# Packed expert numbers, weight loads on another queue and moved scatters in a state-space and mixture-of-experts layer

### What is the reference?

```python
x = x + layernorm(attn(layernorm(x), ...))            # selective scan, 16 states, 256 channels
flat = layernorm(x).reshape(B * T, D)
scores = softmax(flat @ router_w.T + router_bias)
topk_scores, topk_idx = top_k(scores, 4)              # then normalised to a sum of 1
h = silu(einsum('nd,ehd->neh', flat, gate_w)) * einsum('nd,ehd->neh', flat, up_w)
expert_out = einsum('neh,edh->ned', h, down_w)
out = (take(expert_out, topk_idx) * topk_scores).sum(1)
out = out + silu(flat @ sgate_w.T) * (flat @ sup_w.T) @ sdown_w.T    # shared expert
return x + layernorm(out)
```

### What does the change do?

The four expert numbers of a group are clamped, shifted to fields of five bits and summed to one integer on VectorE, and TensorE loads one register for a group, behind the second gate and up product of the group ahead; a shift and a mask on TensorE's sequencer make a column offset from it at each of the eight products that use it. The sums of the last unit's states come ahead of the transposes of the unit before it, and the output projection ahead of that unit's logits. The expert and shared weights are loaded from ScalarE's queue, the shared ones first, in place of SyncE's. Nine units instead of ten are scattered in the first block, and the stage loads that follow move to the second. The places at which VectorE adds the gathered rows change. Cut to its core:

```diff
 ROUTE_CHUNK = 10
-SCATTERED_IN_SCAN = 10
+SCATTERED_IN_SCAN = 9
 EARLY = (13, 14, 15)
...
 EPS = 1e-5
+FIELD, FIELD_BITS = 7, 5
 EXP_LN = "natural_log_exp_and_others"
...
     c_dram = nc.dram_tensor("c_scratch", (UNITS * NQ, QN * UT), F32, kind="Internal").ap()
-    te_dram = nc.dram_tensor("te_scratch", (ALL_GROUPS * GT + GT,), I32, kind="Internal").ap()
+    te_dram = nc.dram_tensor("te_scratch", (ALL_GROUPS,), I32, kind="Internal").ap()
...
             iei, ief = msb("iei", [P, NE], I32), msb("ief", [P, NE])
-            gi, gf = msb("gi", [P, 1], I32), msb("gf", [P, 1])
+            gi, gf = msb("gi", [P, GT], I32), msb("gf", [P, GT])
+            field = msb("field", [P, GT])
             ones32 = msb("ones32", [P, NE])
...
             cnti, cnts, cntf = msb("cnti", [P, NE], I32), msb("cnts", [P, NE], I32), msb("cntf", [P, NE])
-            ends, base, before = msb("ends", [P, NE]), msb("base", [P, NE]), msb("before", [P, NE])
-            tef, tei = msb("tef", [P, 1]), msb("tei", [P, 1], I32)
+            ends, base = msb("ends", [P, NE]), msb("base", [P, NE])
+            tef, tep, tei = msb("tef", [P, GT]), msb("tep", [P, 1]), msb("tei", [P, 1], I32)
...
                     with nc.allow_non_contiguous_dma(reason="a few hundred integers"):
-                        sp.dma_start(te_dram[FIRST_GROUP[q] * GT:FIRST_GROUP[q] * GT + PART_TILES[q]].rearrange("(p o) -> p o", o=1),
-                                     tei[0:PART_TILES[q], :]).then_inc(s_teo, 16)
+                        sp.dma_start(te_dram[FIRST_GROUP[q]:FIRST_GROUP[q] + GROUPS[q]].rearrange("(p o) -> p o", o=1),
+                                     tei[0:GROUPS[q], :]).then_inc(s_teo, 16)
...
                     body(n)
-                    if n == UNITS:
-                        sp.wait_ge(s_sum, UNITS * NCH)
-                        sp.dma_start(WGU, gate_upT).then_inc(s_ew, 16)
-                        sp.dma_start(WD, downT).then_inc(s_ew, 16)
-                        for dst, src in ((sgw, sgateT), (suw, supT), (sdw, sdownT.rearrange("(m p) d -> p m d", p=P))):
-                            sp.dma_start(dst, src).then_inc(s_sw, 16)
                 sp.wait_ge(s_lgst, 16 * UNITS)
...
                 sp.wait_ge(s_stx, 16 * UNITS)
-                for v in (SCATTERED_IN_SCAN, SCATTERED_IN_SCAN + 1):
-                    load_stage(sp, v)
                 sp.wait_ge(s_stT, 16 * UNITS)
...
                 sum_states(UNITS - 1, 13)
+                sum_states(UNITS - 1, 14)
+                sum_states(UNITS - 1, 15)
                 transposed2(UNITS - 2)
-                sum_states(UNITS - 1, 14)
+                out_proj(UNITS - 1)
                 logits(UNITS - 2)
-                sum_states(UNITS - 1, 15)
-                out_proj(UNITS - 1)
                 transposed2(UNITS - 1)
...
                 copy_xn2T(UNITS - 2)
+                act.wait_ge(s_sum, UNITS * NCH)
+                for dst, src in ((sgw, sgateT), (suw, supT), (sdw, sdownT.rearrange("(m p) d -> p m d", p=P))):
+                    act.dma_start(dst, src).then_inc(s_sw, 16)
+                act.dma_start(WGU, gate_upT).then_inc(s_ew, 16)
+                act.dma_start(WD, downT).then_inc(s_ew, 16)
                 copy_out(UNITS - 1)
...
                 pool.iota(iei[:], pattern=[[1, NE]], base=0, channel_multiplier=0).then_inc(s_iota, 1)
-                pool.iota(gi[:], pattern=[[1, 1]], base=0, channel_multiplier=P).then_inc(s_iota, 1)
+                pool.iota(gi[:], pattern=[[P, GT]], base=0, channel_multiplier=GT * P).then_inc(s_iota, 1)
                 pool.wait_ge(s_sel, 16)
...
                     step(dve.tensor_tensor_scan(ends[:], ones32[:], cntf[:], 0.0, ALU.mult, ALU.add))
-                    dve.tensor_tensor(before[:], ends[:], gf[:].to_broadcast([P, NE]), ALU.is_le)
+                    before = prod[:].rearrange("p k j e -> p (k j e)")[:, 0:GT * NE].rearrange("p (t e) -> p t e", t=GT)
+                    dve.tensor_tensor(before, ends[:].unsqueeze(1).to_broadcast([P, GT, NE]),
+                                      gf[:].unsqueeze(2).to_broadcast([P, GT, NE]), ALU.is_le)
                     step(dve.tensor_tensor(base[:], ends[:], cntf[:], ALU.subtract))
-                    dve.tensor_reduce(tef[:], before[:], AX.X, ALU.add)
+                    dve.tensor_reduce(tef[:], before, AX.X, ALU.add)
                     step(dve.tensor_tensor(upto, upto, base[:].unsqueeze(2).to_broadcast([P, NE, T]), ALU.add))
+                    step(dve.scalar_tensor_tensor(out=tef[:], in0=tef[:], scalar=float(NE - 1), in1=field[:],
+                                                  op0=ALU.min, op1=ALU.mult))
+                    step(dve.tensor_reduce(tep[:], tef[:], AX.X, ALU.add))
                     if q > 0:
                         dve.wait_ge(s_teo, 16 * q)
-                    dve.tensor_scalar(tei[:], tef[:], float(NE - 1), None, ALU.min).then_inc(s_te, 1)
+                    dve.tensor_copy(tei[:], tep[:]).then_inc(s_te, 1)
                     dve.wait_ge(s_pr, q + 1)
...
                 dve.memset(ones32[:], 1.0)
+                for j in range(GT):
+                    dve.memset(field[:, j:j + 1], float(1 << FIELD + FIELD_BITS * j))
                 dve.wait_ge(s_fo, 16)
...
-                return 35 + 6 * v - (1 if PART_OF[v] else 0)
+                return 39 + 57 * v // 10
...
-                return 1 if v == ADDED_IN_GROUPS else 8 + 15 * (v - ADDED_IN_GROUPS - 1) // 2
+                return 1 if v == ADDED_IN_GROUPS else 9 + 15 * (v - ADDED_IN_GROUPS - 1) // 2
...
                     load_turned(n)
+                for v in (SCATTERED_IN_SCAN, SCATTERED_IN_SCAN + 1):
+                    load_stage(sp, v)
                 for g in range(NX):
...
             def _(pe):
-                def expert(g, j):
-                    at = g * GT + j
+                def experts(g):
+
+                    most = (NE - 1) * sum(1 << FIELD + FIELD_BITS * j for j in range(GT))
                     return nc.values_load_multi_w_load_instructions(
-                        te_dram[at:at + 1].unsqueeze(0), engines=[mybir.EngineType.PE], min_val=0,
-                        max_val=NE - 1, skip_runtime_bounds_check_because="it is a minimum with NE - 1")[1][0]
+                        te_dram[g:g + 1].unsqueeze(0), engines=[mybir.EngineType.PE], min_val=0,
+                        max_val=most, skip_runtime_bounds_check_because="its four numbers are minima with NE - 1")[1][0]
+
+                def column(packed, j, width):
+
+                    shift = FIELD + FIELD_BITS * j - width.bit_length() + 1
+                    moved = packed >> shift if shift > 0 else packed << -shift
+                    return moved & (NE - 1) * width
...
                     step = step_of_group(g)
-                    after = []
+                    after = None
                     pe.wait_ge(s_xtc, g + 1)
...
                         t = pe.matmul(PGU[step % 2][:, j * 2 * P:(j + 1) * 2 * P], xgT[g % 2][:, j * P:(j + 1) * P],
-                                      WGU[:, bass.ds(es[j], 1), :].rearrange("p e c -> p (e c)"),
+                                      WGU.rearrange("p e c -> p (e c)")[:, bass.ds(column(es, j, 2 * P), 2 * P)],
                                       start=True, stop=True)
...
                             t.then_inc(s_gu, 1)
-                        if g + 1 < ALL_GROUPS:
-                            after.append(expert(g + 1, j))
+                        if j == 1 and g + 1 < ALL_GROUPS:
+                            after = experts(g + 1)
                     return after
...
                         t = pe.matmul(PY[o % 2][:, j * DM:(j + 1) * DM], hgT[g % 2][:, j * P:(j + 1) * P],
-                                      WD[:, bass.ds(es[j], 1), :].rearrange("p e c -> p (e c)"),
+                                      WD.rearrange("p e c -> p (e c)")[:, bass.ds(column(es, j, DM), DM)],
                                       start=True, stop=True)
...
                 pe.wait_ge(s_ew, 32)
-                es = {0: [expert(0, j) for j in range(GT)]}
+                es = {0: experts(0)}
                 for g in range(ALL_GROUPS):
...
                         shared_gates(step_of_chunk(n, mm))
+                        if n == 2 and mm == 0:
+                            load_stage(act, SCATTERED_IN_SCAN + 2)
                 tokens(0)
...
                         hidden_T(g - 1)
-                    for i, v in enumerate(range(SCATTERED_IN_SCAN + 2, UNITS)):
-                        if g == 6 * i:
+                    for i, v in enumerate(range(SCATTERED_IN_SCAN + 3, UNITS)):
+                        if g == 6 * i + 1:
                             load_stage(act, v)
```

### What does the profiler show before the change?

How to read it: one execution, slowest core, us unless ns; L and a number is a source line. 1 busy time by engine, 2 the same in 40 slices (tenths; PEclk the granted TensorE clock), 3 DMA queues, 4 the chain that set the end, 5 groups by cost and what they waited for, 6 DMA issues and landing times. The chain is left out here.

```text
span 1737.4 us, 18955 instructions
## 1 busy us (share of the span) xinstructions
PE 1483.8 (85%) x5560; PEld 789.4 (45%) x5560; DVE 1317.2 (76%) x1915; ACT 876.3 (50%) x1574; POOL 1170.7 (67%) x764
## 2 busy tenths in 40 slices
PE   3589888988998889988998877429999799999996
PEld 1234344434434344433433333206677576766664
DVE  4699999999999999999999999432433354445676
ACT  1666577557657457657647443102344243433445
POOL 0276676667767568989998869767560776377771
PEclk8799999999999899999999889759999899999998
DMA  6133324323332314422322212643664566564332
GB/s 173 50 127 120 118 88 134 124 90 125 111 129 88 109 59 156 154 90 93 104 95 99 89 65 85 246 114 93 178 177 132 139 179 170 147 185 121 85 103 77
DMA packets 172066, 209.30 MB, mean 120 GB/s; under 512 B 17760, under 2 KB 136800, under 8 KB 163424
## 3 DMA queue, kind: packets, MB, share of 16 engines
q1 hardware_dynamic: 151888, 170.57, 31.1%
q0 software_dynamic: 16384, 33.59, 6.6%
q10 hardware_dynamic: 3696, 3.93, 0.7%
HBM read 130.96 MB, written 77.07 MB: 120 GB/s over the span
## 5 line engine op out<-in xcount | busy, mean ns | idle before, releaser
L890 POOL TENSOR_TENSOR ARENA<-ARENA 128x2048 f32<-128x2048 f32 x128 | 580.1, 4532 | 204.5 <-DVE ARENA L996 203.3
L996 DVE TENSOR_TENSOR_SCAN ARENA<-ARENA,RB 128x1024 f32<-128x1024 f32 x256 | 585.4, 2287 | 9.5 <-DVE RB L990 0.7
L516 PE MATMUL Y<-ARENA,idf 128*128 128x512 f32 x1024 | 503.4, 615 | 10.1 <-POOL ARENA L890 10.0
L785 ACT ACTIVATE ARENA<-dl,Aneg 128x510 f32<-128x510 f32 x512 | 337.3, 710 | 226.8 <-DVE ARENA L996 225.7
L1382 POOL DMA_INDIRECT rows<-ys_scratch,IDX x256 | 244.9, 957 | 152.8 <-issue 81.4
L134 POOL DMA_INDIRECT xs_scratch<-stage,IDX x256 | 252.5, 986 | 95.5 <-issue 70.3
L990 DVE TENSOR_TENSOR RB<-xc,RB 128x1024 f32<-128x1024 f32 x256 | 309.5, 1209 | 7.0 <-PE RB L497 6.9
L516 PEld LDWEIGHTS Y<-ARENA,idf 128*128 128x128 f32 x1024 | 197.8, 197 | 189.2 <-issue 149.4
L497 PE MATMUL RB<-bcs,selb 96*128 96x512 bf16 x512 | 159.1, 393 | 105.4 <-DVE ARENA L996 101.5
L1435 PE MATMUL PGU<-ARENA,xgT 128*128 x704 | 207.0, 406 | 5.0 <-issue 2.4
L1606 DVE TENSOR_TENSOR hg<-sg,PGU 128x512 f32<-128x512 f32 x88 | 60.5, 687 | 153.1 <-ACT sg L1503 149.0
(11 more groups left out here) (162 smaller groups left out, 1782.8 us busy)
## 6 DMA issues: line engine op xcount, KB each, us to landing
ARENA<-c_scratch SPq DMA_DIRECT2D x64, 1024.0 KB, 4.7
xs_scratch<-zrow SPq DMA_DIRECT2D x88, 256.0 KB, 6.8
xg<-xs_scratch SPq DMA_DIRECT2D x88, 256.0 KB, 3.3
ys_scratch<-yo SPq DMA_DIRECT2D x88, 256.0 KB
xn_scratch<-xn SPq DMA_DIRECT2D x16, 256.0 KB, 2.4
xn2T_scratch<-xn2T SPq DMA_DIRECT2D x16, 256.0 KB, 2.0
xs_scratch<-stage,IDX POOLq DMA_INDIRECT x256, 2.3
ARENA<-in_gate_upT SPq DMA_DIRECT2D x1, 4096.0 KB, 13.5
```

Source lines behind the costliest of these rows:

```text
L516: t = pe.matmul(Y[h][:], idf[:], state[k % H_RING][:, i * UT:(i + 1) * UT], start=False, stop=p == NPAIR - 1 and i == NP2 - 1)
L785: t = act.activation(a[:, i, :, 1:SEQ], dl[:, u % 2, h, :, 1:SEQ], ACT.Exp, scale=Aneg[:, h, n:n + 1])
L890: pool.tensor_tensor(state_pair[p % (H_RING // NH)], state_pair[p % (H_RING // NH)], Cq[n % CQ_RING][:, at_c:at_c + CW].unsqueeze(1).to_br ...
L996: dve.tensor_tensor_scan(state[k % H_RING], decay[k % A_RING], RB[k % 2][:], 0.0, ALU.mult, ALU.add).then_inc(s_scan, 1)
```

### How long did it take before?

| | us |
|---|---|
| median of 3 runs (lowest to highest) | 1737.75 (1736.33 to 1739.74) |
| the profiled execution, time | 1739.21 |
| its span in the trace | 1737.4 |
| TensorE busy (share of the span) | 1483.8 (85%) |
| VectorE busy | 1317.2 (76%) |
| GpSimd busy | 1170.7 (67%) |
| ScalarE busy | 876.3 (50%) |
| mean granted TensorE clock | 0.942 |

### What happened to the run time?

New time over old: 0.9689, so faster.

The changed kernel takes 1684.59 us (median of 4 runs, 1682.86 to 1686.13) against 1738.74 us for the kernel before in the same comparison: a ratio of 0.9689, 95% interval 0.9672 to 0.9706, so 54 us less. The profiled execution took 1683.95 us, with a span of 1681.8 us against 1737.4.

What follows compares the result with a forecast made beforehand. TensorE was taken to set the pace in the expert groups, and GpSimd's scatters the handover between blocks. The terms summed as 1737.75 - 45 - 18 - 10 + 2 = 1667 us, range 1647 to 1697.

Steps and rivals of the forecast that it cites:

- The groups: Expert groups on TensorE: removing three of four register loads shortens each from 4.11 to 3.6 us, 88 x 0.5 = 45 us less.
- The handover: Between the blocks, waiting for GpSimd: moving one unit's sixteen scatters gains 18 us and does not delay the gathers.
- The support by the sums and the weights' queue: First block's end: earlier sums and the other weight queue keep VectorE's end from replacing the scatters; no separate size given.
- The stop at the first gathered rows: TensorE is held 11.3 us at the first gathered rows; adding them four groups later hides about 10.
- The gathers as the next limit: After the first rows, GpSimd's gathers have little slack against shorter groups; 2 us returned for that.
- The feared reverse: Shifts and masks on TensorE's sequencer cost more than three loads: groups 4.6 us, about 1762 us; chance of slower 0.05.

### Why was the prediction right in direction and 18 us too low?

**The main cause of the measured gain** is a pair of about equal size. Undoing one part at a time costs 24.0 us for the packed expert numbers (with four register loads per group again the kernel took 1708.6 us) and 21.4 us for the moved scatters (with the tenth unit's scatters back in the first block it took 1706.0 us). The places of the adds are worth 6 to 13 us. The order of the sums and the weights' queue, put back together, changed nothing that could be told from zero. The forecast was 1667 us (1647 to 1697), faster; measured were 1684.6 us.

**The groups: right mechanism, size too large.** The prediction held that the idle gaps between the gate and up products come from the register loads, and gave three of the four loads 0.5 us per group, 45 us in all. Measured, between four loads and one with its shifts and masks, are 0.35 us per group, 31 us (the 88 groups took 369.7 us with four loads and 338.8 us with the change). This is the term that was mis-sized. Its error was to give almost the whole excess of the gate and up products (about 2.3 us against 1.78) to the loads that go. With neither loads nor shifts and masks a group takes 3.50 us instead of 4.1, so four loads, with the computing of addresses that belongs to them, cost 51 us over the 88 groups (369.7 - 318.4). The one load that is left still costs 16 of them (with register copies in place of the loads, shifts and masks kept, the groups took 322.7 us instead of 338.8 and the kernel 1674.0), and the shifts and masks that replace the others take about 4 more: 51 - 16 - 4 = 31.

The prices of single parts are known less well than that sum. In the two runs without the later loads TensorE also stopped for 7.6 us (with neither) and 4.2 us (with copies), waiting for VectorE, and in the other two it did not; without these stops the load that is left costs 20 us and the shifts and masks about 8. By the median group period (3.79 us with the change, 3.53 with copies, 3.50 with neither) it is 22 and 3. A register load thus cost TensorE 0.15 to 0.17 us as one of four and 0.18 to 0.25 us alone. The Trainium skill, in "Runtime: NRT & Kernel Launch", section "Instruction fetch mechanics", gives about 200 ns for a load of a register from HBM; these runs' figures lie on both sides of it.

**The handover: right, 18 us forecast, 19.8 in the trace.** The prediction held that GpSimd's scatters, and not VectorE's routing, ended the first block late. With the scatters put back, VectorE's row numbers still came at 1136.3 us and the second block began at 1167.8 instead of 1145.2. The moved scatters did not delay the gathers, as the prediction held: GpSimd was through with them 25.4 us before its first gather.

**The support by the sums and the weights' queue: right in kind, of little weight.** The prediction said that they keep VectorE's end from taking the place of the scatters. They do move it, from 1146.2 to 1136.3 us, but without them TensorE's first product was only 2.0 us later. The Trainium skill, in "Trainium Kernel Development and Optimization", section "Key Constraints", says that all issuing queues share the same 16 DMA engines. The trace fits: the mean busy share of these engines from 1099 to 1127 us was 0.89 before and 0.92 after, so the other queue left them no emptier.

**The stop at the first gathered rows: right, and worth a little more.** Ten of 11.3 us were forecast to vanish, and TensorE no longer waits there. The stop had cost about 13 us: the groups took 382.9 us before, and 369.7 us with four loads and all else as changed. One part of what goes beyond the wait is the clock: after TensorE had stood still from 1360.7 on, its granted clock was 0.50 from 1365 to 1375 us, the lower of its two levels (1.2 GHz in place of 2.4), and the four transposes behind the stop took 1.12 us instead of 0.60. With the old adding places in the changed kernel it stood still for 13.3 us and the kernel took 1696.9 us.

**The gathers as the next limit: right mechanism, size too small.** The prediction returned 2 us for gathers without slack; the late stage became 8.0 us longer. With a quarter fewer gathers for 14 units the kernel took 1678.3 us, and that stage lost 6.8 us. GpSimd issues a unit's sixteen gathers in 20 us whether a group takes 4.1 us or 3.5, and it begins only when the first part's groups are done. So a faster group moves the end in full only through the groups ahead of that point. With loads, shifts and masks all gone the groups saved 20.4 us more, but the time only 15.0 (1669.6 us). The span follows the last gather closely: it ended 32.2 us behind it with the change, with the tenth unit's scatters back, with four loads, with copies and with neither, although the last gather itself ended anywhere from 1635.6 to 1674.2 us. With fewer gathers it was 46.2 us, so there they no longer set the end.

Of the 17.6 us by which the forecast was too low, the groups make up about 11 (45 forecast for their pace and 10 for the stop; 31 and 13 measured, 44.0 for both) and the late stage 6; the handover takes about 2 back. The other 2 to 3 us are the difference between the spans of the two profiles (55.6) and the medians, counted from the forecast's 1737.75 (53.2).

**The feared reverse.** The rival price, shifts and masks that cost more than the three loads, would have given groups of 4.6 us and, as 88 x 0.49 is 43, a time nearer 1763 than the 1762 us given for it. The fifteen or sixteen register operations of a group cost 0.04 to 0.09 us in all, and the groups became shorter.

### What carries over to other kernels?

Before counting a gain for removing some of several like stalls, ask what the ones that stay still cost and what their replacement adds: here three of four register loads gave back 31 of the 51 us that all four cost. When an engine waits at a barrier, read which engine issued last before it; sixteen indirect DMAs at 1.26 us each were the 20 us that the handover gave back. And after speeding up the main engine, time the slowest fixed-rate helper from its first possible start to the end; its length is then the floor of that stretch.

### What did the runs show of the hardware?

Register arithmetic on TensorE's sequencer ran almost entirely behind the matrix products: fifteen or sixteen operations per group cost 0.04 to 0.09 us, while one register load from DRAM cost 0.18 to 0.25 us.

A wait of VectorE between the groups reached TensorE only with what went beyond about 4 us. In the changed kernel VectorE waited 2.4 and 4.2 us for the first two units' gathered rows, and TensorE did not stop. With the adding places of before it waited 17.2 and 7.1 us, and TensorE stopped for 13.3 and 3.0 us.
